# Causal linear attention: scanned products, or chunks of 64 tokens with a state

### What does this kernel compute?

```python
x1 = x + attn(layernorm(x))
out = x1 + ffn(layernorm(x1))

def attn(x):
    q, k, v = ...                       # x @ qkv_w.T + qkv_b, by heads
    q = relu(q) + 1e-06
    k = relu(k) + 1e-06
    kv = cumsum(einsum('bhld,bhle->bhlde', k, v), axis=2)
    k_cum = cumsum(k, axis=2)
    num = einsum('bhld,bhlde->bhle', q, kv)
    den = maximum(einsum('bhld,bhld->bhl', q, k_cum)[..., None], 1e-06)
    return (num / den) @ out_w.T + out_b

def ffn(x):
    probs = softmax(x @ router_w.T)     # the two largest count
    # out = sum over the chosen experts of prob * gelu(x @ w1[e].T) @ w2[e].T
```

### Which lines change?

Each batch is cut into 8 chunks of 64 tokens. Within a chunk, TensorE computes the scores k times q of four heads at a time (32 rows of the array, 64 columns; q is expanded by a mask so that each of a group's four heads stands alone), VectorE multiplies them by the causal mask on the way out of PSUM, and TensorE multiplies by v. What precedes the chunk comes from a state, the sum of k times v over the earlier chunks, which TensorE forms from k by token and v, and VectorE masks to the heads. The numerator of a tile of 128 tokens is the sum of four such score matmuls and one state matmul per group and half. The denominator keeps its scan of k; its product with q moves to GpSimd. v is computed by token. The residual is added by VectorE on the way out of PSUM, not by an identity matmul. The orders of all engines are new; the routing of batch b runs while batch b+2 does, not b+1, and that of the last two after the attention. The warm-up grows from 14 to 20 matmuls, and a bias load is new.

```diff
+C = 64
+CHUNKS = L // C
+G, M = 4, 4
+GW = M * HD
+VW = HD + TB * G * GW
...
-KVS, CUMS, PRODS = 4, 3, 3
-WARM_UP = 14
+WARM_UP = 20
...
-            def replicate(b, s):
...
-                pe.matmul(ps[:, REP_B + g % REPS], spread[:, s - 1].rearrange("p h d -> p (h d)"), v_hi[:, b % 2],
-                          start=True, stop=False)
-                pe.matmul(ps[:, REP_B + g % REPS], spread[:, s - 1].rearrange("p h d -> p (h d)"), v_lo[:, b % 2],
-                          start=False, stop=True).then_inc(s_repp, 1)
...
-                    pe.matmul(ps[:, NUM_B], gather[:, s - 1].rearrange("p h e -> p (h e)"), prod[:, n % PRODS],
-                              start=(s == 1), stop=(s == HD)).then_inc(s_sum, 1)
...
+            def chunk_states(b):
...
+                for t in range(TB):
+                    for first, last, n in ((2 * t, 2 * t + 1, C), (2 * t + 1, CHUNKS - 1, P)):
+                        if first == last:
+                            continue
+                        for g in range(G):
+                            v = v_by_tile[0:n, t, g].unsqueeze(1).to_broadcast([n, last - first, M, HD])
+                            mm = pe.matmul(ps[GW * g:GW * g + GW, X_B, GW * first:GW * last].rearrange(
+                                "p (c m e) -> p c m e", c=last - first, m=M),
+                                k_tok[0:n, t, GW * g:GW * g + GW], v, start=(t == 0), stop=True, skip_group_check=True)
+                mm.then_inc(s_stp, 1)
+
+            def score(b, t):
+                n = TB * b + t
+                pe.wait_ge(s_sc, n)
...
+                for half in range(2):
+                    at = P * t + C * half
+                    for g in range(G):
+                        mm = pe.matmul(ps[C * half:C * half + C, g, 0:M * C].rearrange("p (m i) -> p m i", m=M),
+                                       kT[GW * g:GW * g + GW, b % 2, at:at + C],
+                                       q_exp[GW * g:GW * g + GW, b % 2, :, at:at + C], start=True, stop=True,
+                                       skip_group_check=True)
+                mm.then_inc(s_scp, 1)
+
+            def numerator(b, t):
...
+                for half in range(2):
+                    c = 2 * t + half
+                    if c > 0:
+                        for g in range(G):
+                            pe.matmul(ps[GW * g:GW * g + GW, NUM_B + half, C * t:C * t + C],
+                                      states[:, b % 2, c - 1, GW * g:GW * g + GW], qT[:, b % 2, C * c:C * c + C],
+                                      start=True, stop=False, skip_group_check=True)
+                pe.wait_ge(s_sc, n + 1)
+                for m in range(M):
+                    for g in range(G):
+                        for half in range(2):
+                            mm = pe.matmul(ps[GW * g:GW * g + GW, NUM_B + half, C * t:C * t + C],
+                                           v_block(b, half, m, t, g), scores[C * half:C * half + C, n % 2, g, m],
+                                           start=(m == 0 and 2 * t + half == 0), stop=(m == M - 1), skip_group_check=True)
+                mm.then_inc(s_num, 1)
...
+            def score_out(b, t):
...
+                dve.tensor_tensor(scores[:, n % 2], ps[:, 0:G, 0:M * C].rearrange("p g (m i) -> p g m i", i=C),
+                                  cs["past"].unsqueeze(1).unsqueeze(1).to_broadcast([P, G, M, C]),
+                                  ALU.mult).then_inc(s_sc, 1)
+
+            def expand_q(b):
...
+                for m in range(M):
+                    dve.tensor_scalar(q_exp[:, b % 2, m], qT[:, b % 2], cs["member"][:, m:m + 1], None,
+                                      ALU.mult).then_inc(s_qx, 1)
...
             for b in range(B):
...
+                score_out(b, 0)
+                states_out(b)
+                if b >= 1:
+                    back_divide(b - 1)
+                if b >= 2:
+                    route(b - 2, 0, 13)
+                score_out(b, 1)
+                if b >= 1:
+                    back_x2(b - 1)
+                    back_statistics(b - 1)
+                if b + 1 < B:
+                    front_q(b + 1)
+                denominator(b)
+                score_out(b, 2)
+                if b + 1 < B:
+                    expand_q(b + 1)
+                if b >= 2:
+                    route(b - 2, 13, ROUTE)
+                if b == B - 1:
+                    table(0, 0, len(TABLE_STEPS[0]))
+                score_out(b, 3)
+                if b + 1 < B:
+                    front_v(b + 1)
+                    scan(b + 1)
+                if b + 2 < B:
+                    front_statistics(b + 2)
```

More of the change, by code:

```diff
@@ L128, in block_kernel @@
         kT = sb("kT", [P, 2, L])
[L129 to L134, removed]
+        qT = sb("qT", [P, 2, L])
+        q_exp = sb("q_exp", [P, 2, M, L])
+        k_tok = sb("k_tok", [P, TB, D])
+        v_exp = sb("v_exp", [P, 2, M * VW])
+        states = sb("states", [P, 2, CHUNKS - 1, D])
+        scores = sb("scores", [P, 2, G, M, C])
+        kcum = sb("kcum", [P, L])
+        prod = sb("prod", [P, L])
         den = sb("den", [P, P])
@@ L234, in block_kernel, with counts, v_diag, v_block @@
         assert FULL_AFTER[-1] < PEELED and TILES - PEELED >= 3 and RING % 2 == 0
[L236 to L255, removed]
+        def counts():
+            return ps[:, Y_B, 0:E]
+        def v_diag(b):
+            return v_exp[:, b % 2].rearrange("p (m c) -> p m c", c=VW)[:, :, 0:TB * G * GW].rearrange(
+                "p m (r c) -> p m r c", c=GW)[:, :, :, 0:HD]
+        def v_block(b, half, m, t, g):
+            at = (m * TB + t) * G * GW + g * GW
+            return v_exp[C * half:C * half + C, b % 2, at:at + GW]
         def pad(engine, e):
@@ L279, in _ @@
             sp.dma_start(cst[:], const).then_inc(s_cst, 16)
-            for dst, src in ((w_qkv, qkv_wT), (b_qkv, qkv_bT), (w_out, out_wT), (b_out, out_b), (w_rt, router_wT)):
+            for dst, src in ((w_qkv, qkv_wT), (b_qkv, qkv_bT), (bv, v_b), (w_out, out_wT), (b_out, out_b), (w_rt, router_wT)):
                 sp.dma_start(dst[:], src).then_inc(s_wa, 16)
@@ L360, in residual_bias, with product @@
                                    b_out[:].unsqueeze(1).to_broadcast([P, TB, D]), ALU.add).then_inc(s_xb, 1)
[L362 to L372, removed]
+            def product(b):
+                pool.wait_ge(s_q, b + 1)
+                pool.wait_ge(s_cum, b + 1)
                 if b > 0:
-                    pool.wait_ge(s_xn2, TB * b)
-                layernorm_scale(1, b, s_mv2, s_rs2)
+                    pool.wait_ge(s_denp, b)
+                pool.tensor_tensor(prod[:], qT[:, b % 2], kcum[:], ALU.mult).then_inc(s_prod, 1)
             def sort(b, i):
@@ L394, in _ @@
             pool.memset(padding[:, D + 1:ROW], NOWHERE).then_inc(s_set_pool, 1)
-            pool.wait_ge(s_set_pool, 6)
-            front(0)
+            pool.memset(v_exp[:, 0], 0.0).then_inc(s_set_pool, 1)
+            pool.wait_ge(s_set_pool, 7)
+            front_scale(0)
             residual_bias(0)
-            for s in (1, 2):
-                if s in POOL_KVS:
-                    key_value(0, s)
+            front_scale(1)
             for b in range(B):
[L402 to L415, removed]
+                product(b)
+                if b + 1 < B:
+                    residual_bias(b + 1)
+                if b >= 1:
+                    back_scale(b - 1)
+                if b >= 2:
+                    for i in range(TB * TOPK // 2):
+                        sort(b - 2, i)
+                if b + 2 < B:
+                    front_scale(b + 2)
+                if b >= 2:
+                    for i in range(TB * TOPK // 2, TB * TOPK):
+                        sort(b - 2, i)
             zero, last_row = pool.alloc_register("row_zero"), pool.alloc_register("last_row")
@@ L428, in send @@
                     oob_is_err=False).then_inc(s_ys[t], 16)
+            back_scale(B - 1)
             for i in range(TB * TOPK):
-                if i == 4:
-                    back(B - 1)
                 sort(B - 2, i)
@@ L531, in _ @@
             front_xT(0)
[L532 to L536, removed]
-            for b in range(B):
[L538 to L556, removed]
-                    if s == 5 and b >= 1:
-                        back_logits(b - 1)
-                    if s == 7:
-                        rden_out(b)
-                    if s == 7 and b == B - 1:
-                        rows_out(0, 0)
-                        rows_out(1, 1)
-                    if s == 8 and b >= 1:
-                        back_exp(b - 1)
+            front_k(0)
+            keys_by_token(0)
+            front_norm(1)
+            for b in range(B):
+                if b + 1 < B:
+                    front_xT(b + 1)
+                if b + 1 < B:
+                    front_k(b + 1)
+                if b >= 2:
+                    back_exp(b - 2)
+                if b >= 1:
+                    back_norm(b - 1)
```

(202 more changed lines are left out.)

373 lines of the change are left out of this document (117 added, 256 removed).

### Where does the old version spend its time?

One profiled execution on the slowest core, in us unless ns is written; L12 is line 12 of the kernel. 1 busy time (PEld: TensorE's weight loads), 2 busy tenths in 40 slices (PEclk: granted clock), 3 DMA queues, 4 the chain that ended last, 5 costly groups with the idle time before them and its releaser, 6 DMA issues.

```text
span 217.3 us, 4466 instructions
## 1 busy us (share of the span) xinstructions
PE 173.3 (80%) x1077; PEld 127.0 (58%) x1078; DVE 161.5 (74%) x437; ACT 78.7 (36%) x165; POOL 116.3 (54%) x137
## 2 busy tenths in 40 slices
PE   8495899789677896575768999699899999999800
PEld 2142446445334364242445589699799999999700
DVE  3738999999999999999988378879744444444532
ACT  2123544186312763021423144733344443444200
POOL 2507327653328778366730757567777744555520
PEclk9859699999999999998595799999999999999985
DMA  5994000000000000000112103135533322226744
GB/s 155 304 428 181 0 2 0 3 0 0 2 0 15 12 28 25 25 25 25 37 38 52 37 25 75 56 92 119 134 89 87 88 73 73 58 56 156 226 120 125
DMA packets 18659, 16.54 MB, mean 76 GB/s; under 512 B 2621, under 2 KB 17343, under 8 KB 18384
## 3 DMA queue, kind: packets, MB, share of 16 engines
q1 hardware_dynamic: 15792, 11.82, 18.5%
q0 software_dynamic: 2272, 4.24, 5.8%
q10 hardware_dynamic: 576, 0.27, 0.4%
HBM read 10.50 MB, written 6.27 MB: 77 GB/s over the span
## 4 chain that ended last, share of the span: by engine, by line
DVE 42%; PE 34%; issue 12%; DMA 4%; POOL 2%; DVEq 2%; ACT 1%; POOLq 0%; SPq 0%
PE ps L751 11%; PE ps L803 11%; DVE cum L907 11%; DVE prod L916 7%; PE ps L656 4%; DVE st L841 3%; DVE kv L887 2%; DVE hit L952 2%; DVEq L1092 1%; DVE w1e L1095 1%; DMA yk<-results 1%; PE ps L739 1%; DMA x_tok<-x 1%; PE ps L612 1%; DMA results<-ys,dest 1%
## 5 line engine op out<-in xcount | busy, mean ns | idle before, releaser
L425 POOL DMA_INDIRECT results<-ys,dest x39 | 39.1, 1003 | 24.0 <-DVE ys L1104 16.8
L656 PE MATMUL ps<-prod,gather 128*128 128x512 f32 x64 | 38.6, 691 | 14.0 <-DVE prod L916 14.0
L803 PE MATMUL ps<-w,hid 128*128 x312 | 42.0, 278 | 2.0 <-DVE ys L1104 1.4
L369 POOL TENSOR_TENSOR kv<-kT,vrep 128x512 f32<-128x512 f32 x20 | 25.3, 1269 | 32.0 <-ACT vrep L488 22.0
L751 PE MATMUL ps<-xsT,w1e 128*128 128x128 f32 x312 | 42.2, 279 | 0.1
L384 POOL DMA_INDIRECT sorted_rows<-rows,slots x32 | 32.4, 1012 | 18.3 <-DVE rows L992 9.9
L803 PEld LDWEIGHTS ps<-w,hid 128*128 128x128 f32 x312 | 37.9, 192 | 3.3 <-issue 3.1
L751 PEld LDWEIGHTS ps<-xsT,w1e 128*128 128x128 f32 x312 | 38.8, 196 | 0.5 <-ACT xsT L529 0.5
L907 DVE TENSOR_TENSOR_SCAN cum<-kv,ps 128x512 f32<-128x512 f32 x32 | 38.4, 1201 | 0.9 <-POOL kv L369 0.9
L1095 DVE COPY w1e<-w 128x512 f32 x39 | 17.3, 444 | 17.3 <-issue 10.4
L635 PE MATMUL ps<-v_hi,spread 128*128 128x512 f32 x32 | 25.3, 792 | 1.3 <-DVE kv L887 1.0
(11 more groups left out here) (128 smaller groups left out, 225.9 us busy)
## 6 DMA issues: line engine op xcount, KB each, us to landing
xs<-sorted_rows SPq DMA_DIRECT2D x39, 65.0 KB, 1.9
w<-w1T SPq DMA_DIRECT2D x1, 2048.0 KB, 9.7
w<-w2T SPq DMA_DIRECT2D x1, 2048.0 KB, 14.1
yk<-results SPq DMA_DIRECT2D x8, 256.0 KB, 4.0
x_tok<-x SPq DMA_DIRECT2D x4, 256.0 KB, 3.7
out<-x SPq DMA_DIRECT2D x4, 256.0 KB, 2.3
results<-ys,dest POOLq DMA_INDIRECT x39, 2.4
sorted_rows<-rows,slots POOLq DMA_INDIRECT x32, 2.3
```

Source lines behind the costliest of these rows:

```text
L369: pool.tensor_tensor(kv[:, g % KVS], kT[:, b % 2], vrep[:, kvs_before(b, s, True) % 2], ALU.mult).then_inc(s_kv_p, 1)
L425: pool.indirect_dma_start(out=results[:, :], out_offset=bass.IndirectOffsetOnAxis(ap=dest[t][:, 0:1], axis=0), in_=ys[t][:], in_offset=Non ...
L656: pe.matmul(ps[:, NUM_B], gather[:, s - 1].rearrange("p h e -> p (h e)"), prod[:, n % PRODS], start=(s == 1), stop=(s == HD)).then_inc(s_s ...
L803: mm = pe.matmul(ps[:, RES_BS[t % 2], 0:D], hid[t % 2][:, P * c:P * c + P], w2[:, bass.ds(w + D * c, D)], start=(c == 0), stop=(c == HC - 1))
```

### How long did it take before?

| | |
|---|---|
| measured time | 219.42 us |
| span of the profiled execution | 217.3 us |
| TensorE matmul busy | 173.3 us (80%) |
| VectorE busy | 161.5 us (74%) |
| ScalarE busy | 78.7 us (36%) |
| GpSimd busy | 116.3 us (54%) |
| chain that ended last | VectorE 42%, TensorE 34%, issue 12% |

### What happened to the run time?

Run time went up by 1.4%.

The changed kernel takes 223.46 us (median of 4 runs, 220.86 to 227.22) against 219.5 us before: a ratio of 1.0141, 95% interval 1.008 to 1.0201. On another chip it took 221.7 us (ratio 1.0114, 1.0023 to 1.0205). It is slower by 1.1 to 1.4%, which both intervals separate from the time before. The ratios leave out the slow executions of each kernel (over 1.5% above its fastest), the medians don't.

A forecast was written before the change was run, and what follows sets the result against it. VectorE was taken to bound the attention stage, TensorE the expert stage, hardly touched. From 219.5 us before, about 24 us gained over four batches and some 3 us given back led to a forecast of 199 us, range 187 to 214.

The forecast's parts named there:

- VectorE's load: Attention stage, per batch: 18.4 us of scans and products go, about 11 us of evictions and others come, leaving near 17 us.
- TensorE's load: Attention stage, per batch: some 15 us of matmuls go, at most 13 us come, so no more than 18 us needed.
- 2.5-fold: Least overlap of matmuls on parts of TensorE's array, from denominator matmuls: 0.42 us against 1.05 us for eight passes.
- A batch should take 18 to 20 us: Attention stage: batch length with engines alternating in places, from about 25 us; about 24 us gained over four batches.
- the single score buffer: Attention stage: it makes VectorE and TensorE alternate in places, so a batch should take 18 to 20 us.
- I give back some 3 us: Start waits for one more load; third batch's routing, formerly hidden, falls into first expert tiles: some 3 us lost.
- The strongest way to slower: Small matmuls don't overlap, TensorE needs some 38 us per batch, kernel about 270 us; chance of slower 0.10.

### Why was the prediction wrong?

I had forecast 199 us; the kernel took 223.46 us, by the ratio of its runs 1.4% more than before. The main cause: the attention stage ends 14.8 us earlier (110.0 us, not 124.8), and the expert stage, which I had taken as hardly touched, loses all of it and more. From the attention's end to the start of the last matmul of the experts' second projection it takes 98.3 us where it took 80.5. The first matmul of that projection starts only 4.6 us earlier than before (121.0 us, not 125.6), and from there to the last one it takes 87.3 us where it took 79.7. What stands behind that takes 1.0 us more. Against the forecast, some 9 us are missing in the attention stage and some 15 us behind it.

- **VectorE's load: right.** I forecast about 17 us per batch after scans and products go; it is busy 14.4, 16.6 and 19.8 us in the second to fourth batch, the last with a batch's routing and the table of the expert tiles in it.
- **TensorE's load: right.** I forecast at most 18 us per batch; at nearly full clock its own work was 17.6 to 18.3 us. The overlap was better than the 2.5-fold that I read from the denominator sums: sixteen score passes of 256 columns took 0.69 us, against 4.2 us at the 0.131 us per 128 columns of full-width passes, six-fold. The Trainium skill, "TensorE: Matmul & The Clock Gate", section "Why this matters for your kernels", in the rows on small K and small M, has matmuls on different parts of the array run at once; the trace agrees.
- **"A batch should take 18 to 20 us": wrong, a term mis-sized.** The second to fourth took 22.8, 26.4 and 23.5 us, where the second and third took 26.0 and 27.2 before, and the stage gained 14.8 us and not 24. Even that flatters the batches: the first three together gained 2.5 us, and the other 12.3 us lie in the fourth, out of which the first expert matmuls and most of the third batch's routing had moved. Two things are in the length of a batch. VectorE and TensorE wait for each other more than I allowed: in the kernel with only the routing's order changed, whose third batch ran at full clock, that batch still took 23.2 us, while TensorE worked 17.6 us and VectorE 16.6 us in it. That the single score buffer, which I had named, makes these waits isn't shown, since no run had a second one; TensorE also waits there for the residual, for v and for the routing's results, which VectorE makes in order. And behind waits such as one of 2.07 us for VectorE to bring v out of PSUM the granted clock fell to half, at which the numerator of a tile took 1.19 us instead of 0.86. With dummy matmuls that filled TensorE's longest waits the clock stayed up, and the attention ended at 105.7 us instead of 110.0 (108.1 in a repeat). The Trainium skill, "TensorEngine Tiling (Array Packing)", section "PSUM Bottleneck", says that tiling speeds up TensorE but not the evacuation of PSUM; here the score matmuls of a tile take 0.69 us and their eviction 1.21 us, so the trace agrees.
- **"I give back some 3 us": wrong, the step that decides the sign.** I counted only one load and the third batch's routing. The load cost nothing that shows: the first score starts at 15.4 us, the first scan before at 15.5 us. The rest of the step failed. Before, the routing of each batch ran mostly inside the next one, and hardly more than the fourth's was left behind the attention. Now it runs two batches later, and the last two batches' runs behind the attention. So the first expert tile waits for the second batch's scattered rows (TensorE's longest wait is 5.1 us, at half clock afterwards), and the routing of the fourth batch sits between the first tiles on engines that work in order (waits of 2.3, 1.9, 1.6 and 0.8 us). With that routing put ahead of the end of the first tile, and nothing else changed, the time from the first to the last matmul of the second projection shrank from 87.3 to 76.7 us, though the first came 5.7 us later, and the kernel took 218.49 us. With the dummies as well it took 212.56 us (ratio to before 0.9801, 0.9692 to 0.991), and with the second batch also routed earlier 210.66 us (0.9579, 0.9511 to 0.9647), 11.0 us below the changed kernel on the same chip. Each edit alone came to 218.2 to 219.2 us, which the runs don't separate from the time before. What the order is worth shows with the dummies in both kernels, on one chip: 219.2 us without it and 212.56 us with it, with no overlap of their runs. So the order of the routing is shown to be worth 6.6 us. The rest of what was lost behind the attention is read from the trace alone: the stretch of 98.3 us still takes 93.3 us with the other order and the dummies.
- **The strongest way to slower: wrong mechanism.** I had named small matmuls that don't overlap, with about 270 us. They overlap six-fold; the kernel is slower for the reasons above.

Some 12 us between 210.66 us and the forecast stay. By the trace of the kernel with all three edits they lie in batches of 23 us, and in the 16.8 us between the attention's end and the first second-projection matmul, in which the fourth batch's routing now stands in the open. Hiding that routing in expert tiles, as the kernel before did, while keeping the other edits, wasn't tried.

### What carries over to other kernels?

When a stage gets shorter, look for the work that was hidden in it: here it was the routing, and the next stage's first input hung on it. Price the next stage from the moment its inputs exist, not from the moment the engine comes free. And two engines with some 17 us of work each that wait for each other's results within a batch took 23 us, so add the waits of the chain to the larger of the two loads. Here VectorE's load fell by 11 us of 26, and the second batch became 3.2 us shorter.

### What did the runs show of the hardware?

Dummy matmuls in the waits held the granted clock at 1.0 (the higher of its two levels, 2.4 GHz) through matmuls on parts of the array: it was 1.0 from 48 to 96 us in that run, where without them it was 0.50 (the lower, 1.2 GHz) from 56 to 64 us and 0.57 from 80 to 96 us. In the changed kernel it fell after TensorE had waited 2.07 us, and the router's logits behind that wait took 1.87 us, against 1.06 us with the dummies.

A wait of that length isn't always followed by a fall. In the repeat of the changed kernel, which has no dummies, the waits of 2.08 us for v in the second and the third batch are alike, but the clock was 0.50 from 56 to 64 us behind the first and 1.00 from 80 to 96 us behind the second. Why it fell behind one and not the other, these runs don't show. The second also shows, like the run with the dummies, that the small matmuls themselves don't bring the clock down.
